# Expert stages of a small language-model tower: second matmuls by expert and half of the batch, or by pairs of experts on the column halves

**Profile.** How to read it: one execution, slowest core, us unless ns; L and a number is a source line. 1 busy time by engine, 2 the same in 40 slices (tenths; PEclk the granted TensorE clock), 3 DMA queues, 4 the chain that set the end, 5 groups by cost and what they waited for, 6 DMA issues and landing times.

```text
span 129.6 us, 2282 instructions; the slowest of 8 cores (128.5 to 129.6 us)
## 1 busy us (share of the span) xinstructions
PE 118.9 (92%) x744; PEld 83.6 (64%) x744; DVE 84.8 (65%) x351; ACT 73.1 (56%) x155; POOL 34.7 (27%) x62
## 2 busy tenths in 40 slices
PE   5799999999999999997999899889997999999992
PEld 1472857558657756775777686668676857657751
DVE  3875496787961466878657866876697586351461
ACT  5303499668999932753635281548145525959610
POOL 6975500472029306403300422040304040000000
PEclk9999999999999999999999999999999999999999
DMA  2989998800000000000000000000000000000001
GB/s 65 187 223 287 301 311 293 329 25 0 0 3 0 5 0 0 3 0 5 0 0 0 0 0 0 5 0 0 3 0 5 0 0 0 0 0 3 5 0 40
DMA packets 2254, 6.80 MB, mean 52 GB/s; under 512 B 673, under 2 KB 1089, under 8 KB 1730
## 3 DMA queue, kind: packets, MB, share of 16 engines
q1 hardware_dynamic: 2208, 6.65, 17.3%
q0 software_dynamic: 32, 0.00, 0.0%
q10 hardware_dynamic: 2, 0.00, 0.0%
HBM read 6.52 MB, written 0.13 MB: 51 GB/s over the span
## 4 chain that ended last, share of the span: by engine, by line
PE 68%; DVE 18%; issue 5%; DMA 3%; ACT 3%; POOL 1%; ACTq 0%; DVEq 0%; POOLq 0%
PE PS L1197 12%; PE PS L1209 9%; PE PS L1374 4%; PE PS L1078 4%; DVE mom L718 4%; PE PS L1367 3%; DMA pp_i<-in_itok 3%; PE PS L1115 3%; PE PS L1032 3%; PE PS L1051 2%; PE PS L1307 2%; PE PS L1330 2%; DVE var L732 2%; DVE Xn L753 2%; DVE Cen L733 2%
## 5 line engine op out<-in xcount | busy, mean ns | idle before, releaser
L447 POOL TENSOR_TENSOR rt<-var,power 128x2 f32<-128x2 f32 x28 | 19.1, 695 | 60.4 <-DVE var L732 43.4
L562 ACT ACTIVATE Hd<-PS,moev 128x512 f32<-128x512 f32 x32 | 19.9, 696 | 4.4 <-PE PS L1197 4.1
L1209 PE MATMUL PS<-Hd,w2m 128*64 128x256 f32 x128 | 16.2, 388 | 0.1
L1032 PE MATMUL PS<-warm 128*128 128x512 bf16 x40 | 12.9, 430 | 1.5 <-DVE warm L653 1.5
L1197 PE MATMUL PS<-SA,w1h 128*128 128x512 f32 x32 | 13.3, 416 | 0.0
L904 DVE SCALAR_TENSOR_TENSOR Tmp<-PS,moev,Wb 128x256 f32<-128x256 f32 x12 | 5.8, 484 | 11.2 <-PE PS L1209 8.5
L1197 PE MATMUL PS<-SA,w1l 128*128 128x512 f32 x32 | 12.7, 395 | 0.0
L1209 PEld LDWEIGHTS PS<-Hd,w2m 128*64 128x64 f32 x128 | 8.5, 136 | 5.7 <-ACT Hd L562 1.7
L718 DVE BATCH_NORM_STATS2 mom<-PS 128x6 f32<-128x128 f32 x24 | 7.1, 295 | 7.2 <-PE PS L1374 4.1
L493 ACT COPY XT<-PS 128x128 f32<-128x128 f32 x9 | 2.4, 265 | 11.6 <-PE PS L1078 11.6
L1078 PE MATMUL PS<-ident,Xn 128*128 128x128 f32 x20 | 6.5, 327 | 2.4 <-DVE Xn L753 2.0
(11 more groups left out here) (231 smaller groups left out, 257.5 us busy)
## 6 DMA issues: line engine op xcount, KB each, us to landing
w1r<-in_w1e SPq DMA_DIRECT2D x2, 1024.0 KB, 13.0
w2m<-in_w2e SPq DMA_DIRECT2D x2, 512.0 KB, 13.6
bd<-in_bd SPq DMA_DIRECT2D x1, 1024.0 KB, 12.2
f<-in_f SPq DMA_DIRECT2D x1, 1024.0 KB, 14.4
wa<-in_wa SPq DMA_DIRECT2D x1, 386.5 KB, 5.0
f<-in_f SPq DMA_DIRECT2D x1, 256.0 KB, 14.9
rows<-in_rows SPq DMA_DIRECT2D x1, 256.0 KB, 15.2
early<-in_early SPq DMA_DIRECT2D x1, 157.0 KB, 2.5
```

The costliest lines, as they stand in the source:

```text
L447: gp.tensor_tensor(rt[:, slot, c], var[:, slot, c], power[:, c], ALU.pow).then_inc(done[j], 1)
L562: ac.activation(Hd[:, i % HBUFS, c, :], up_bank(e, c), ACT.Gelu if m == 0 else ACT.Relu, bias=b1a[:, m, e, c:c + 1]).then_inc(up_read, 1)
L1032: te.matmul(where, warm[:, 0:P], warm[:, :], start=True, stop=True)
L1209: ins = te.matmul(down_slot(e)[s * D:(s + 1) * D, :], w2m[m][:, e, c * D:(c + 1) * D], Hd[:, i % HBUFS, c, s * S:(s + 1) * S], start=(c == ...
```

**Timings so far.**

- time, median of 3 runs (lowest to highest): 132.6 us (131.78 to 132.73)
- the profiled execution: its own time: 131.46 us
- its span on the slowest core: 129.6 us (8 cores: 128.5 to 129.6)
- granted TensorE clock: 0.997 to 1.0
- busy: TensorE / its weight loads: 118.9 us (92%) / 83.6 us (64%)
- busy: VectorE / ScalarE / GpSimd: 84.8 us (65%) / 73.1 us (56%) / 34.7 us (27%)
- shares of the chain that ended last: TensorE 68%, VectorE 18%, issue 5%

**Reference program.**

```
gate_scores = jnp.einsum('bsd,ed->bse', x, Wg) + bg
topk_scores, topk_idx = jax.lax.top_k(gate_scores, K)          # K = 2
topk_probs = jax.nn.softmax(topk_scores, axis=-1)
combine = jnp.sum(topk_probs[..., None] * jax.nn.one_hot(topk_idx, E), axis=-2)
for e in range(E):                                              # E = 8, all experts are computed
    h = jax.nn.relu(jnp.einsum('bsd,hd->bsh', x, W1[e]) + b1[e])
    y = jnp.einsum('bsh,dh->bsd', h, W2[e]) + b2[e]
    out = out + combine[..., e:e + 1] * y
```

**Patch.** The downs, the routing weights and the sums go by pairs of experts. `down(k)` puts expert 2k on the lower and 2k+1 on the upper column half, each over all 512 tokens. `spread`, `Wb`, `weigh` and `gather` handle a pair with 512 columns; the two halves are summed only in the turn back, by a stationary-side product with two stacked 64 x 64 identities (`folded`). The last pair goes by token tiles (`down_last`), and for tile 0 VectorE adds `Acc` to it ahead of the turn. `Hd` has four buffers for three. TensorE's order becomes four ups, the turn of the weights, the downs of experts 0 and 1, two spreads, two ups, a pair of downs, and so on; ScalarE makes expert 3's hidden units ahead of the copy of the turned weights. Some waits go through other semaphores.

```diff
-HBUFS = 3
+HBUFS = 4
+PAIRS = E // 2
...
+        b2p = sb("b2p", [P, 2, PAIRS])
+        Acc = sb("Acc", [P, TOK])
+        Tmp = sb("Tmp", [P, 2, TOK])
+        Wb = sb("Wb", [P, PAIRS, TOK])
+        CT = sb("CT", [P, TOK])
...
-        chl = sb("chl", [P, NJ, P // KP, KP])
+        chl = sb("chl", [P, NG, P // E, E])
-        sel01 = sb("sel01", [P, E, P])
-        sel = sb("sel", [P, E, P])
+        sel01 = sb("sel01", [P, PAIRS, P])
+        sel = sb("sel", [P, PAIRS, P])
+        folded = sb("folded", [P, D])
...
-        def down_slot(e):
-            return PS[:, 5 + e % 2, 0:W]
-
-        gate_ps, ct_ps = PS[:, 4, 0:NG * 2 * E], PS[:, 4, 0:W]
+        def down_slot(k):
+            return PS[:, 5 + k % 2, :]
+        def last_slot(j):
+            return PS[:, (6, 0)[j], 0:W]
+        gate_ps, ct_ps = PS[:, 4, 0:NG * 2 * E], PS[:, 4, :]
...
-            sv = sel01[:, :, :].rearrange("k e (s d) -> k e s d", s=NS)
+            sv = sel01[:, :, :].rearrange("k p (r d) -> k p r d", r=2)
             for part in range(2):
-                step(gp.affine_select(out=sv, in_=sv, compare_op=ALU.not_equal, fill=1.0, base=-KP * part,
-                                      pattern=[[-1, E], [-E, NS], [0, D]], channel_multiplier=1))
+                step(gp.affine_select(out=sv, in_=sv, compare_op=ALU.not_equal, fill=1.0, base=-E * part,
+                                      pattern=[[-2, PAIRS], [-1, 2], [0, D]], channel_multiplier=1))
...
                         if i >= HBUFS:
-                            act.wait_ge(down_made, i - HBUFS + 1)
+                            stage, pair_ = (i - HBUFS) // E, (i - HBUFS) % E // 2
+                            if pair_ < PAIRS - 1:
+                                act.wait_ge(down_made, stage * (PAIRS - 1) + pair_ + 1)
+                            else:
+                                act.wait_ge(last_down[NJ - 1], stage + 1)
                         ac.activation(Hd[:, i % HBUFS, c, :], up_bank(e, c), ACT.Gelu if m == 0 else ACT.Relu,
                                       bias=b1a[:, m, e, c:c + 1]).then_inc(up_read, 1)
                 def weights_out(k):
-                    act.wait_ge(wb_made, m * E // 2 + k + 1)
-                    ac.copy(Wb[:, 2 * k:2 * k + 2, :].rearrange("p e n -> p (e n)"), wb_ps(k)).then_inc(wb_read, 1)
+                    act.wait_ge(wb_made, m * PAIRS + k + 1)
+                    ac.copy(Wb[:, k, :], wb_ps(k)).then_inc(wb_read, 1)
                 hidden(0)
                 act.wait_ge(gap_ready, m + 1)
                 ac.activation(rr[:, 1, :], rr[:, 0, :], ACT.Tanh, scale=0.5).then_inc(tanh_ready, 1)
                 hidden(1)
                 hidden(2)
+                hidden(3)
                 act.wait_ge(ct_made, m + 1)
                 ac.copy(CT[:, :].bitcast(F32R), ct_ps).then_inc(ct_read, 1)
-                for c in range(HC):
-                    hidden(3, [c])
-                    weights_out(c)
+                for k in range(2):
+                    weights_out(k)
                 if m == 0:
                     act.wait_ge(l1_in, L1_DMAS * 16)
                     ac.mul(bd1[:, :, 1, :], bd1[:, :, 1, :], QK_SCALE).then_inc(wk_scaled, 1)
...
                 if m == 0:
                     gain(1)
                 hidden(5)
-                for k in range(HC, E // 2):
+                for k in range(2, PAIRS):
                     weights_out(k)
...
+            step(ve.tensor_copy(folded[0:D, :], ident[0:D, 0:D]))
+            ve.tensor_copy(folded[D:P, :], ident[D:P, D:P]).then_inc(folded_ready, 1)
+            dve.wait_ge(moev_in, 16)
+            for r in range(2):
+                step(ve.tensor_copy(b2p[r * D:(r + 1) * D, :, :],
+                                    b2c[r * D:(r + 1) * D, :, :].rearrange("p m (k r) -> p m k r", r=2)[:, :, :, r]))
...
-                ve.tensor_tensor(comb[:, :, :], t1, t2, ALU.add).then_inc(comb_made, 1)
-                dve.wait_ge(comb_made, m + 1)
-
-                c = comb[:, :, :].rearrange("p (j s) e -> p j (s e)", j=NJ)
-                ve.tensor_copy(chl[:, :, 0, 0:NS * E].bitcast(F32R), c).then_inc(chi_ready, 1)
-                dve.wait_ge(chi_ready, m + 1)
-                ve.tensor_tensor(chl[:, :, 1, 0:NS * E].bitcast(F32R), c, chl[:, :, 0, 0:NS * E],
+                step(ve.tensor_tensor(comb[:, :, :], t1, t2, ALU.add))
+                step.settle()
+                step(ve.tensor_copy(chl[:, :, 0, :].bitcast(F32R), comb[:, :, :]))
+                step.settle()
+                ve.tensor_tensor(chl[:, :, 1, :].bitcast(F32R), comb[:, :, :], chl[:, :, 0, :],
                                  ALU.subtract).then_inc(comb_ready, 1)
-            def weigh(m, e):
-                i = m * E + e
-                dve.wait_ge(wb_read, (m * E + e) // 2 + 1)
-                dve.wait_ge(down_made, i + 1)
-                dst = Acc[:, :] if e == 0 else Tmp[:, e % 2, :]
-                if e == E - 1:
+            def weigh(m, k):
+                dve.wait_ge(wb_read, m * PAIRS + k + 1)
+                if k == PAIRS - 1:
                     for j in range(NJ):
-                        ve.scalar_tensor_tensor(tile(dst, j), tile(down_slot(e), j), b2c[:, m, e:e + 1],
-                                                tile(Wb[:, e, :], j), ALU.add, ALU.mult).then_inc(
-                                                    down_read if j == NJ - 1 else last_read, 1)
+                        dve.wait_ge(last_down[j], m + 1)
+                        ve.scalar_tensor_tensor(part(Tmp[:, k % 2, :], j), pair(last_slot(j)), b2p[:, m, k:k + 1],
+                                                part(Wb[:, k, :], j), ALU.add, ALU.mult).then_inc(last_read[j], 1)
+                        if j == 0:
+                            dve.wait_ge(acc_done, (m + 1) * (PAIRS - 2))
+                            dve.wait_ge(last_read[0], 2 * m + 1)
+                            ve.tensor_tensor(part(Tmp[:, k % 2, :], 0), part(Tmp[:, k % 2, :], 0), part(Acc[:, :], 0),
+                                             ALU.add).then_inc(last_read[0], 1)
                     return
-                ve.scalar_tensor_tensor(dst, down_slot(e), b2c[:, m, e:e + 1], Wb[:, e, :], ALU.add,
-                                        ALU.mult).then_inc(down_read, 1)
-
-            def gather(m, e):
-                dve.wait_ge(down_read, m * E + e + 1)
-                if e >= 2:
-                    dve.wait_ge(acc_done, m * (E - 2) + e - 1)
-                ve.tensor_tensor(Acc[:, :], Acc[:, :], Tmp[:, e % 2, :], ALU.add).then_inc(acc_done, 1)
+                dve.wait_ge(down_made, m * (PAIRS - 1) + k + 1)
+                ve.scalar_tensor_tensor(Acc[:, :] if k == 0 else Tmp[:, k % 2, :], down_slot(k), b2p[:, m, k:k + 1],
+                                        Wb[:, k, :], ALU.add, ALU.mult).then_inc(down_read, 1)
+            def gather(m, k):
+                dve.wait_ge(down_read, m * (PAIRS - 1) + k + 1)
+                if k >= 2:
+                    dve.wait_ge(acc_done, m * (PAIRS - 2) + k - 1)
+                ve.tensor_tensor(Acc[:, :], Acc[:, :], Tmp[:, k % 2, :], ALU.add).then_inc(acc_done, 1)
             def split_weights(e):
...
                 routes(m)
                 if m == 0:
                     lower(range(3, E))
-                for e in range(E):
-                    weigh(m, e)
-                    if 0 < e < E - 1:
-                        gather(m, e)
+                for k in range(PAIRS):
+                    weigh(m, k)
+                    if 0 < k < PAIRS - 1:
+                        gather(m, k)
...
-                def down(e):
-                    i = m * E + e
-                    pe.wait_ge(up_read, HC * (i + 1))
-                    if i >= 2:
-                        pe.wait_ge(down_read, i - 1)
+                def down(k):
+                    pe.wait_ge(up_read, HC * (m * E + 2 * k + 2))
+                    pe.wait_ge(down_read, m * (PAIRS - 1) + max(k - 1, 0))
                     for c in range(HC):
-                        for s in range(NS):
-                            ins = te.matmul(down_slot(e)[s * D:(s + 1) * D, :], w2m[m][:, e, c * D:(c + 1) * D],
-                                            Hd[:, i % HBUFS, c, s * S:(s + 1) * S], start=(c == 0), stop=(c == HC - 1))
+                        for r in range(2):
+                            e = 2 * k + r
+                            ins = te.matmul(down_slot(k)[r * D:(r + 1) * D, :], w2m[m][:, e, c * D:(c + 1) * D],
+                                            Hd[:, (m * E + e) % HBUFS, c, :], start=(c == 0), stop=(c == HC - 1))
                     ins.then_inc(down_made, 1)
+                def down_last(j):
+                    pe.wait_ge(up_read, HC * (m + 1) * E)
+                    if j == 0:
+                        pe.wait_ge(down_read, m * (PAIRS - 1) + PAIRS - 2)
+                    for c in range(HC):
+                        for r in range(2):
+                            e = E - 2 + r
```

(82 more changed lines are left out.)

**Outcome.** Change in run time: +2.5%.

| | before | after |
|---|---|---|
| time, median | 132.24 us (131.78 to 132.73) | 135.72 us (134.44 to 137.09) |
| ratio, with 95% interval | | 1.0248 (1.0183 to 1.0314) |
| profiled execution: its own time, span of the slowest core | 131.46, 129.6 us | 137.09, 135.4 us |
| the same, span of core 1 | 129.4 us | 131.5 us |
| instructions of TensorE / VectorE | 744 / 351 | 700 / 341 |

A forecast was written before the change was run, and what follows sets the result against it. The order around the routing weights in the first expert stage was taken to decide, with TensorE's streaming unchanged: 132.6 + 1.6 (first stage) - 0.25 (second stage) = 133.95, predicted as 134.0 us, range 132.7 to 134.9.

The forecast's parts named there:

- TensorE's streaming: Both expert stages: stays as long; 16 down matmuls of 256 columns cost 1.95 us, 8 of 512 about 1.87.
- First stage, up to the end of the downs: First expert stage: up(3) idles TensorE 1.2 us, spread ready about 38.25 for 35.96, downs end 49.9 for 48.06.
- the order around the routing weights: First expert stage: up(3) ahead of the weights' turn and down(0) decides; loss of 1.6 us after the tail's give-back.
- Second stage, TensorE: Second expert stage: no splits due, ScalarE keeps up, TensorE drops the stall ahead of down(0), about 0.45 us.
- The end of both stages: First stage's tail gives back about 0.25 us; VectorE, behind at the second's end, gives half back, leaving gain 0.25.
- The cost of VectorE's instructions: Second expert stage, 512 columns: 0.75 us for a weighing and 0.69 for an addition.
- The other side: ScalarE's idle absorbs late spread: first stage loses 0.9 us, second gains 0.6, giving 132.9; same 0.39, faster 0.09.

**Why the prediction was right in its direction and wrong in its size.**

The main cause, outright: TensorE's streaming stayed as long as it was, but the new order and the larger pieces made TensorE wait inside the first stage and at the end of both. From the first up matmul of the first expert stage to the last copy of the second one a core needs 99.84 us for 96.88. Of these 2.96 us, 1.97 arise until the downs of the first stage end, 0.36 behind them until the second stage starts, 1.16 behind the downs of the second stage; its downs themselves end 0.51 sooner. With the turn, the fourth up and the spreads put ahead of the first pair's downs in the first stage, and one fold moved, the sum fell to 97.92 us, so these two orders account for 1.92 of the 2.96.

**First stage, up to the end of the downs: right in time, but only half of it is the order.** The prediction said that the fourth up, placed ahead of the turn of the routing weights, would wait for VectorE's split, that ScalarE would get the spread weights 2.3 us later, and that the downs would end 1.84 us later. The trace shows a wait of 1.17 us there, a copy 2.44 us later, a wait of 0.90 us of the last downs for ScalarE, and 1.97 us. So the path holds; what was too simple is the reason given for it, the order around the routing weights. The kernel before, with this order and no pairs, ended those downs 0.89 us later; the changed kernel, with the spreads put ahead of its first downs so that ScalarE has the weights as early as before, 0.94 us later. So order and pairs each cost about 0.9 us. A pair's downs need two experts' hidden units and take 1.94 us: they don't fit the gap ahead of the turn (0.68 us idle). And both last experts' downs, 1.95 us, stand behind the last hidden, where with the same order and one expert at a time the downs ended 1.13 us behind it.

**Second stage, TensorE: right in size, not in its place.** A gain of about 0.45 us to the end of the downs was predicted, from a stall ahead of the first expert's downs; it is 0.51 (17.27 for 17.78 us). But the kernel before shows no stall of that length there (core 1, second stage):

```profile
110.35 0.40 PE L1197 MATMUL PS<-SA,w1l 128*128 128x512 f32 x1
...
110.67 1.08 PE L1209 MATMUL PS<-Hd,w2m 128*64 128x256 f32 x8
...
113.51 2.21 PE L1209 MATMUL PS<-Hd,w2m 128*64 128x256 f32 x16
...
118.19 1.95 PE L1209 MATMUL PS<-Hd,w2m 128*64 128x256 f32 x16
```

The downs start 0.32 us after the last up matmul, where ups follow each other by 0.23: 0.09 us is lost. A longer stall lies among the downs of experts 1 and 2, which took 2.21 us where the next sixteen matmuls took 1.95. The rest is spread thin, so the size came out partly by luck.

**The end of both stages: the step that failed.** The prediction had the tail of the first stage give back 0.25 us and VectorE take back 0.2 us of the second stage's gain: a term of -0.05 us in all. Measured, it is 0.36 + 1.16 = +1.52 us, which is nearly the whole miss (predicted 1.35, measured 2.96). The cost of VectorE's instructions was right: 0.75 and 0.69 us for 512 columns. For the addition, the Trainium skill's page "VectorE: DVE Perf Modes" (section "The TRN2 errata — SBUF-src ops pay a fixed extra latency per instruction") states 691 ns for 512 fp32 columns; the trace agrees with 0.69 us.

What went wrong is what these sums do to TensorE, and TensorE's own work behind them had no term. In the second stage the turn began 0.15 us after the downs before; now it begins 0.94 us after them, as TensorE waits for VectorE's sum for tile 0. Before, four matmuls for `Acc` could run while VectorE weighed the last expert's output, and four more followed; from the end of the downs to the start of the last copy it took 1.34 us. Now three folds of four matmuls each, about 0.45 us apart, all start after that sum, and it takes 2.50 us. One of the three did not need that sum: it reads `Acc`, ready at 126.29 us in the trace, but is issued at 127.83, because it stands behind a fold that waits. With that fold put ahead of the waiting one the last copy came 0.51 us sooner and the second stage started 0.39 us sooner. So the fold's place explains all of the 0.36 us behind the first stage and 0.51 of the 1.16 behind the second. The other 0.65 us fall where two folds still wait for VectorE's sums; that these sums are the reason is read from the trace, and no run changed them. The Trainium skill's page "TensorE: Matmul & The Clock Gate" (section "Step-by-step: what each phase is for") says that the matmuls stay in program order and only weight loads are pulled ahead; the trace agrees, as TensorE had ended its downs at 126.43 us and the ready matmuls still started at 127.83.

**The other side, that ScalarE's idle time would absorb the late spread: it did not.** ScalarE's last hidden ended 1.5 us later after the first up. With its four weight scalings moved behind that hidden, TensorE's wait of 0.90 us vanished and the downs ended 1.15 us sooner, but the second stage started only 0.64 us sooner: VectorE's sums of 512 columns then ended last. Two limits lie close together at the end of the first stage, and taking one away brings out the other. So with the spreads, the fold and the scalings all moved, the sum stayed at 97.88 us, 1.00 over the kernel before.

With the spreads and the fold alone moved, 1.04 us were left: the downs of the first stage ended 0.94 us later than before the change and the end of the second stage took about 0.65 us longer, while its downs ended 0.51 us sooner. That this rest belongs to the pairs follows from what these runs leave in place; no run took it apart further.

The timed difference, 3.5 us between the medians (2.4 to 4.2 by the interval of the ratio), holds the 2.96 us from the traces; what is over that lies outside the two stages or within the scatter of the executions. In the profiled execution the slowest core lost time in two transfers that the change does not touch, the load of `pp_i` ahead of the stages (5.3 us for 2.9 on core 1) and the store of the output behind them (2.8 us for 1.7). Why they were longer there stays open.

**What to carry to other kernels.**

Making units of work larger saves instructions, but it also makes the fillers larger: ask what each wait was filled with before, and whether the larger piece can still start there. At the end of a stage, count the matmuls that stand behind the last sum of another engine, one by one, and put first what is ready first. And when a wait is taken away, look for the next one close behind it before putting its whole length into a sum.

**What the runs showed of the hardware.**

A fold has 128 x 128 data as weights and streams 64 columns. Its matmuls pace at 0.45 / 4 = 0.11 us. The kernel before streamed 128 columns on weights of the same size in its turn (core 2, first stage):

```profile
48.75 0.61 PE L1267 MATMUL PS<-ident,Tmp 128*128 128x128 f32 x4
...
49.19 1.03 PE L1032 MATMUL PS<-warm 128*128 128x512 bf16 x4
```

Its four matmuls paced at 0.44 / 4 = 0.11 us too. Halving the columns saved nothing here; four matmuls a tile for two doubled the time that TensorE takes to turn one sum. Nor did longer downs gain: eight of 512 columns took 1.94 us in the changed kernel, sixteen of 256 took 1.95 us before.
